# Attention on eight cores: projections fed between the key tiles, with matmuls on row halves

## The chip, the cores and the metric

One Trainium2 chip, all 8 cores, each with the same program on its own 2048 of the 16,384 query tokens and the 4096 tokens of their sequence as keys. No core waits for another. The time is that of the slowest core, in device microseconds. Engines: TensorE (PE, with its weight loads PEld), VectorE (DVE), ScalarE (ACT), GpSimd (POOL) and the queues of transfers on SyncE and GpSimd (SPq, POOLq).

## What is computed

```python
# x [4, 4096, 1024], qkv_w [3072, 1024], 16 heads of 64
x = _layernorm(x)                       # as the kernel has it ahead of the block
qkv = jnp.einsum('bsd,ed->bse', x, qkv_w) + qkv_b
scores = jnp.einsum('bhqe,bhke->bhqk', q, k) * scale      # scale = 1/8
attn = jax.nn.softmax(scores, axis=-1)
out = jnp.einsum('bhqk,bhke->bhqe', attn, v)
out = jnp.einsum('bsd,ed->bse', out, proj_w) + proj_b
```

Then come residuals, norms and a feed-forward part with a router, eight small experts, a shared expert and a refining MLP (`_forward`). That part is the kernel's third stretch and isn't touched.

## The kernel before

Stage A, projections (`pre_tensor` and its like, lines 277 to 578). 32 tiles of 128 tokens are normalised on ScalarE (L524), transposed on TensorE (L345) and put into `XnT` by VectorE (L445). The weights take the same way into `wT`. The tokens go in eight chunks of 512. For each chunk TensorE makes 8 key tiles, in the first four chunks 8 query tiles (L394), and 8 value tiles (L397), each as 8 matmuls of 512 columns over four banks in turn. VectorE or ScalarE adds the bias (L470, L554, L477), squares are summed for a bound on the scores (L370), and keys, queries and values are written to DRAM (`s_kt`, `s_qt`, `s_v`).

Stage B, attention (`att_*`, lines 593 to 792). A head's keys, queries and values come back from DRAM (`load_head`). Keys and queries have a 65th row that carries the softmax shift. A tile u is 128 keys by 512 queries of one head; there are 2048. They go in groups of three: three score matmuls (L706), one exponential of 1536 columns on ScalarE (L755) into one of four buffers `Ab`, three values matmuls (L723) that add up 65 rows in banks 6 and 7, the last row being the sum. TensorE's order is values of group n, scores of group n+4. Scores have two buffers of three banks, so scores of group n+4 wait for exponential n+2. After each half head (64 tiles) VectorE copies the sums out (L777) and TensorE's next values wait for it; the reciprocal of the sums goes through DRAM to be spread over the rows (L779, L783). GpSimd loads the weights of the third stretch meanwhile.

Then the head stage projects the result (L836), and the feed-forward stage follows. A block of instructions starts when all engines have ended the one before.

## Time and profile before

| | |
|---|---|
| median of 2 runs | 2416.82 us (2415.6 to 2418.03) |
| the profiled execution | 2418.26 us, its span 2416.7 |
| spans of the 8 cores | 2400.3 to 2416.7 us |
| PE / PEld busy | 2120.6 / 1053.9 us |
| ACT busy | 1637.3 us |
| DVE busy | 1017.7 us |
| POOL busy | 277.1 us |
| DMA | 256.42 MB, mean 106 GB/s |
| granted TensorE clock, mean | 0.955 of full speed |

Busy times are of one core, the slowest, over the whole span. They count an engine as busy from an instruction's start to its modelled end, and for TensorE these overlap: the time between two starts says what a matmul costs in a stream. A busy share is an average over stages with different limits, so the rows below are taken stage by stage.

### The profile page before, as it was taken

The numbers are of one execution on the slowest core, as the hardware profiler recorded it, in microseconds if no ns is written. First come the engines' busy times: TensorE is split into PE (matmuls) and PEld (weight loads), VectorE is DVE, ScalarE is ACT, GpSimd is POOL, SyncE is SP. The second block draws the span as 40 slices with busy tenths as digits, with TensorE's granted clock in tenths as the row PEclk, the third lists the DMA queues.
The fourth block names the chain that finished last, engine by engine and source line by source line (L and its number), as shares of the span: only waits on it lengthen the run. The fifth ranks groups of instructions, "written<-read, shape, count | busy, mean of one in ns | idle before, by whom it ended". The sixth has DMA issues, their size and how long they took to land. (4 is left out here: it accounts for less than half of the span.)

```text
span 2416.7 us, 35587 instructions; the slowest of 8 cores (2400.3 to 2416.7 us)
## 1 busy us (share of the span) xinstructions
PE 2120.6 (88%) x11253; PEld 1053.9 (44%) x11344; DVE 1017.7 (42%) x1432; ACT 1637.3 (68%) x1832; POOL 277.1 (11%) x317
## 2 busy tenths in 40 slices
PE   4999996999999999999999865888979797989875
PEld 3444442444444444444444433463636363645533
DVE  6433652000001000001000566677595959596870
ACT  1344334999999999999999445656556556655542
POOL 1200000110011110000000230001121202021212
PEclk9999997999999999999999987989999999999988
DMA  8995754333332222222110471023545444363546
GB/s 183 136 161 100 131 73 101 72 75 84 84 78 62 62 62 45 49 45 45 32 32 10 138 244 58 18 80 111 170 140 166 140 131 160 113 200 105 184 157 209
DMA packets 192241, 256.42 MB, mean 106 GB/s; under 512 B 80112, under 2 KB 110832, under 8 KB 191040
## 3 DMA queue, kind: packets, MB, share of 16 engines
q1 hardware_dynamic: 143536, 216.67, 33.6%
q0 software_dynamic: 48528, 37.47, 9.7%
q8 instruction: 101, 1.65, 0.3%
q14 instruction: 76, 0.62, 0.1%
HBM read 228.18 MB, written 50.59 MB: 115 GB/s over the span
## 5 line engine op out<-in xcount | busy, mean ns | idle before, releaser
L755 ACT ACTIVATE Ab<-pf 128x1536 bf16<-128x1536 f32 (+1 forms) x683 | 922.8, 1525 | 21.2 <-PE pf L723 16.9
L706 PE MATMUL pf<-QTa,KTa 65*128 65x512 bf16 x2048 | 556.3, 380 | 29.7 <-DMA QTa<-C 17.6
L723 PE MATMUL pf<-Ab,Vb 128*65 128x512 bf16 x2048 | 554.6, 380 | 10.8 <-DVE Osb L777 10.8
L1257 ACT ACTIVATE T<-pf 128x512 f32<-128x512 f32 x480 | 261.5, 605 | 106.7 <-PE pf L1090 41.6
L723 PEld LDWEIGHTS pf<-Ab,Vb 128*65 128x65 bf16 x2048 | 226.1, 111 | 242.7 <-issue 23.8
L706 PEld LDWEIGHTS pf<-QTa,KTa 65*128 65x128 bf16 x2048 | 160.0, 96 | 336.4 <-issue 246.4
L777 DVE COPY Osb<-pf 65x1024 f32<-65x1024 f32 x32 | 39.1, 1221 | 601.3 <-PE pf L723 601.3
L1153 PE MATMUL pf<-ring,hrT 128*128 128x512 bf16 x510 | 137.8, 396 | 50.3 <-DMA ring<-s_fw 49.3
L394 PE MATMUL pf<-XnT,wT 128*128 128x512 bf16 x748 | 178.2, 382 | 3.3 <-DVE XnT L445 1.3
L1085 PE MATMUL pf<-CW,HL 128*128 128x512 bf16 x458 | 138.6, 412 | 19.5 <-ACT T L1257 17.5
L532 ACT ACTIVATE sqt<-Kst 128x512 bf16<-128x512 bf16 x64 | 40.3, 629 | 155.9 <-DVE Kst L470 144.3
L1090 PE MATMUL pf<-CW,HG 128*128 128x512 bf16 x466 | 134.6, 392 | 0.9
L1001 PE MATMUL pf<-intT,ring 128*128 128x256 bf16 x1024 | 116.2, 275 | 13.3 <-ACT intT L1227 8.4
L783 DVE TENSOR_TENSOR OT<-Osb,rb 64x1024 bf16<-64x1024 f32 x32 | 39.0, 1218 | 192.2 <-DMA rb<-s_rc 192.2
L397 PE MATMUL pf<-wT,XnT 128*128 128x512 bf16 x500 | 114.8, 379 | 1.7 <-DVE wT L445 1.3
L394 PEld LDWEIGHTS pf<-XnT,wT 128*128 128x128 bf16 x768 | 74.4, 98 | 87.8 <-issue 4.8
L1001 PEld LDWEIGHTS pf<-intT,ring 128*128 128x128 bf16 x1024 | 100.2, 99 | 27.6 <-issue 15.5
L1153 PEld LDWEIGHTS pf<-ring,hrT 128*128 128x128 bf16 x512 | 48.9, 99 | 121.6 <-issue 69.3
L1257 ACT ACT_TABLE_LOAD x64 | 82.1, 1283 | 14.9 <-PE pf L1082 14.0
L1597 POOL TENSOR_TENSOR FO<-FO,XB 128x1024 f32<-128x1024 f32 x16 | 70.7, 4420 | 154.1 <-ACT FO L1296 154.1
L1085 PEld LDWEIGHTS pf<-CW,HL 128*128 128x128 bf16 x480 | 48.5, 103 | 87.2 <-issue 42.8
L1210 ACT ACTIVATE hrT<-pf,fb_pp 128x256 bf16<-128x256 f32 x128 | 52.8, 471 | 48.3 <-PE pf L1001 48.2
(228 smaller groups left out, 2483.3 us busy)
## 6 DMA issues: line engine op xcount, KB each, us to landing
ring<-s_fw SPq DMA_DIRECT2D x384, 256.0 KB, 5.0
xt<-xb SPq DMA_DIRECT2D x32, 512.0 KB, 15.5
s_v<-Vst SPq DMA_DIRECT2D x8, 1040.0 KB, 15.7
Vb<-s_v SPq DMA_DIRECT2D x16, 520.0 KB, 7.6
s_kt<-Kst SPq DMA_DIRECT2D x8, 1024.0 KB, 9.4
KTa<-s_kt SPq DMA_DIRECT2D x16, 512.0 KB, 7.0
rb<-s_rc SPq DMA_DIRECT2D x32, 256.0 KB, 4.5
f2f<-fw SPq DMA_DIRECT2D x16, 512.0 KB, 6.6
```

The source lines that it names most:

```text
L394: mm = t.matmul(bank(u % 4), wTv[:, kc, e0:e0 + 128], XnTv[:, c & 1, kc, :], start=kc == 0, stop=kc == 7)
L397: mm = t.matmul(bank(u % 4), XnTv[:, c & 1, kc, (v // 2) * 128:(v // 2 + 1) * 128], wTv[:, kc, 2048 + (v % 2) * 512:2560 + (v % 2) * 512], ...
L706: mm = t.matmul(bank(u % 6), KTa[bi][0:65, kt * 128:(kt + 1) * 128], QTa[bi][0:65, q0:q0 + 512], start=True, stop=True)
L723: mm = t.matmul(bank(6 + hf)[0:65, :], Vbv[:, kt, :], Abuf[n % 4][:, u % 3 * 512:u % 3 * 512 + 512], start=kt == 0, stop=kt == 31)
L755: a.activation(out=Abuf[n % 4][:, 0:w], in_=bank(3 * (n % 2), 3)[:, 0:w], func=AF.Exp, scale=0.125) \
L1001: mm = t.matmul(ps, weights(kc), rhs[kc], start=kc == 0, stop=kc == last)
L1085: t.matmul(ps, HLv[it][:, c, tok], CWv[:, c, cols], start=c == 0, stop=False)
L1090: mm = t.matmul(ps, HGv[it][:, c, tok], CWv[:, c, cols], start=False, stop=c == 3)
L1153: mm = t.matmul(bank(4 + hf), hrTv[:, i, b * 128:(b + 1) * 128], ring[:, base + hf * 512:base + hf * 512 + 512], start=False, stop=i == 15)
L1210: a.activation(out=dst, in_=pf[0:parts, tile_at[n]:tile_at[n] + 256], func=AF.Gelu, bias=bias) \
L1257: a.activation(out=TS[slot][:, hf * 512:(hf + 1) * 512], in_=bank(n % 4), func=func) \
L1597: q.tensor_tensor(FO[B % 2], FO[B % 2], XB, ALU.add)
```

## The change

Stages A and B become one block.

- Ahead of attention only the normalised tokens are made (`XnT` now holds all 4096, evacuated by ScalarE) and head pair 0 is projected. Nothing of keys, queries and values goes to DRAM.
- Attention goes by head pairs j and steps p, 128 steps a pair, 1024 in all. A step is 128 keys by 512 queries for both heads of the pair. Head 0 of a pair has rows 0 to 63 of `Kp` and `Qp`, head 1 rows 64 to 127, so the two score matmuls are on the two row halves of the array (`scores`) and write two banks.
- The values are made as four matmuls of 64 keys each: `values(p, 0)` has rows 0 to 63 for one head beside rows 64 to 127 for the other, `values(p, 1)` crosses them. The two pairs write the same two banks crosswise, so the second waits for TensorE's own end of the first (`t_av1`). Beside each head's 64 value columns stand 64 columns of ones, so the sums come out on 64 rows and need no trip through DRAM.
- The keys, queries and values of head pair j+1 (values two pairs at a time) are projected in pieces of two matmuls of 256 columns, four pieces a step, between the scores and the values. A unit of 16 pieces uses banks 6 and 7, and crosses them at piece 8 (`t_cr`). The next unit waits for its evacuation (`v_e`). Squares for the bound on the scores are made on VectorE and summed by two matmuls (`NK`, `NQ`).
- The score shift is now ScalarE's bias. The exponentials have 1024 columns.
- The expert weights are loaded after the last projection, into the place of `XnT`. The weight tiles of the output projection (`P`) are transposed in the last head pair.

The diff, cut to its core:

```diff
@@ the separate projection stage goes (pre_sync, pre_gpsimd, pre_vector, pre_scalar, pre_tensor)
-                for kc in range(8):
-                    if v < 0:
-                        e0 = 1024 + i * 128 if i < 8 else (i - 8) * 128
-                        mm = t.matmul(bank(u % 4), wTv[:, kc, e0:e0 + 128], XnTv[:, c & 1, kc, :],
-                                      start=kc == 0, stop=kc == 7)
-                    else:
-                        mm = t.matmul(bank(u % 4), XnTv[:, c & 1, kc, (v // 2) * 128:(v // 2 + 1) * 128],
-                                      wTv[:, kc, 2048 + (v % 2) * 512:2560 + (v % 2) * 512],
-                                      start=kc == 0, stop=kc == 7)
-                mm.then_inc(sem["t_u"], 1)
...
@@ att_tensor before
-                mm = t.matmul(bank(u % 6), KTa[bi][0:65, kt * 128:(kt + 1) * 128],
-                              QTa[bi][0:65, q0:q0 + 512], start=True, stop=True)
-            mm.then_inc(sem["t_qk"], 1)
...
-                mm = t.matmul(bank(6 + hf)[0:65, :], Vbv[:, kt, :], Abuf[n % 4][:, u % 3 * 512:u % 3 * 512 + 512],
-                              start=kt == 0, stop=kt == 31)
...
@@ what is projected when
+    def queue_unit(kind, j, i):
+        if kind in ("WK", "WQ", "WV", "P"):
+            weight_order.append(len(units))
+        units.append((kind, j, i))
...
+        queue_unit("K", 0, c)
+        queue_unit("V", 0, 2 * c)
+        queue_unit("NK", 0, c)
+        if c < 4:
+            queue_unit("Q", 0, c)
+        queue_unit("V", 0, 2 * c + 1)
+        if c < 4:
+            queue_unit("NQ", 0, c)
+        first_of.append(len(units))
+    for j in range(7):
+        jv = j // 2 * 2 + 2
+        queue_unit("WK", j + 1, 0)
+        queue_unit("WQ", j + 1, 0)
+        for i in range(13):
+            if i < 12:
+                queue_unit("K" if i < 8 else "Q", j + 1, i % 8)
+            if i in (1, 2) and j % 2 == 0 and jv < 8:
+                queue_unit("WV", jv + i - 1, 0)
+            if 3 <= i < 11 and jv < 8:
+                queue_unit("V", jv, j % 2 * 8 + i - 3)
+            if i >= 1:
+                queue_unit("NK" if i <= 8 else "NQ", j + 1, (i - 1) % 8)
+        first_of.append(len(units))
+    for k in range(8):
+        queue_unit("P", k, 0)
+    unit_no = {u: n for n, u in enumerate(units)}
+    square_no = {u: n for n, u in enumerate(u for u in units if u[0] in ("K", "Q"))}
+    def unit_pieces(n):
+        return 16 if units[n][0] in ("K", "Q", "V") else 1
+    fed = {}
+    def spread(j):
+        at_step = 0
+        for n in range(first_of[8 + j], first_of[9 + j]):
+            for k in range(0, unit_pieces(n), 4):
+                fed[j, at_step] = (n, k, min(k + 4, unit_pieces(n)))
+                at_step += 1
+            if units[n][0] in ("NK", "NQ") and n + 1 < first_of[9 + j]:
+                at_step += 1
+        assert at_step <= 126, at_step
+    for j in range(7):
+        spread(j)
+    for k in range(8):
+        fed[7, 12 * k + 12] = (first_of[15] + k, 0, 1)
@@ att_gpsimd, after the last projection
+        g.wait_ge(sem["t_u"], made(7))
...
+        for k in range(4):
+            load_weights(loaded + k)
+            g.dma_start(out=CWv[:, k, :], in_=ew2.rearrange("e h n -> (e h) n")[k * 128:(k + 1) * 128, :]) \
...
+        load_weights(loaded + 5)
+        for w in range(16):
+            g.dma_start(out=ew1b[:, w * 512:(w + 1) * 512].rearrange("p (e j) -> p e j", e=8),
+                        in_=ew1[:, w * 128:(w + 1) * 128, :].rearrange("e p j -> p e j")) \
@@ att_tensor
+        def piece(n, k):
+            kind, j, i = units[n]
+            if k == 0 and n >= 1:
+                t.wait_ge(sem["v_e"], n)
+            lo, hi = bank(6), bank(7)
...
+            elif kind in ("K", "Q"):
+                c0, kc = (0 if kind == "K" else 128), k % 8
+                if k == 8:
+                    t.wait_ge(sem["t_cr"], cross_no[n] + 1)
+                for r in range(2):
+                    s = (k // 8 + r) % 2
+                    mm = t.matmul((lo, hi)[s][:, 0:256], wkqv[64 * r:64 * r + 64, kc, c0:c0 + 128],
+                                  XnTv[64 * r:64 * r + 64, kc, i * 512 + s * 256:i * 512 + s * 256 + 256],
+                                  start=k == 0, stop=k == 15)
+                if k == 7:
+                    mm.then_inc(sem["t_cr"], 1)
+                if k == 15:
...
+                    s = (k // 8 + r) % 2
+                    mm = t.matmul((lo, hi)[s][:, 0:256],
+                                  XnTv[64 * r:64 * r + 64, kc, i * 256 + s * 128:i * 256 + s * 128 + 128],
+                                  wvv[64 * r:64 * r + 64, kc, :], start=k == 0, stop=k == 15)
...
+                m = square_no[kind[1], j, i]
+                t.wait_ge(sem["v_sq"], m + 1)
+                for r, ps in ((0, lo), (64, hi)):
+                    mm = t.matmul(ps, onesb[r:r + 64, :], sqt[m % 2][r:r + 64, :],
+                                  start=True, stop=True)
...
+        def scores(p):
+            j, qb, kt = p // 128, p // 32 % 4, p % 32
+            if p >= 2:
+                t.wait_ge(sem["a_exp"], p - 1)
+            if p % 128 == 0:
+                t.wait_ge(sem["v_e"], made(j))
+            for a in range(2):
+                mm = t.matmul(bank(2 * (p % 2) + a), Kp[j % 2][64 * a:64 * a + 64, kt * 128:(kt + 1) * 128],
+                              Qp[j % 2][64 * a:64 * a + 64, qb * 512:(qb + 1) * 512], start=True, stop=True)
+            mm.then_inc(sem["t_qk"], 1)
+        def values(p, turn):
+            j, kt = p // 128, p % 32
+            for r in range(2):
+                a = (p + turn + r) % 2
+                mm = t.matmul(bank(4 + a), Vpw[64 * r:64 * r + 64, j % 4, kt, 64 * a:64 * a + 128],
+                              Abuf[p % 4][64 * r:64 * r + 64, a * 512:(a + 1) * 512],
+                              start=kt == 0 and turn == 0, stop=kt == 31 and turn == 1)
+            return mm
+        def values_first(p):
+            t.wait_ge(sem["a_exp"], p + 1)
+            if p % 32 == 0 and p > 0:
+                t.wait_ge(sem["v_s"], p // 32)
+            values(p, 0).then_inc(sem["t_av1"], 1)
+        def values_second(p):
+            t.wait_ge(sem["t_av1"], p + 1)
+            values(p, 1).then_inc(sem["t_av"], 1)
+        t.wait_ge(sem["v_ident"], 1)
+        for c in range(8):
+            if c == 0:
+                for n in range(4):
+                    piece(n, 0)
+            for rt in range(4 * c, 4 * c + 4):
+                token_tile(rt)
+            t.wait_ge(sem["a_tr"], 4 * c + 4)
+            for n in range(max(first_of[c], 4), first_of[c + 1]):
+                for k in range(unit_pieces(n)):
+                    piece(n, k)
+        scores(0)
+        scores(1)
+        for p in range(NP):
+            if p + 2 < NP:
+                scores(p + 2)
+            if (p // 128, p % 128) in fed:
+                n, k0, k1 = fed[p // 128, p % 128]
+                for k in range(k0, k1):
+                    piece(n, k)
+            values_first(p)
+            values_second(p)
@@ att_scalar
+        for p in range(NP):
+            if p % 128 == 0:
+                a.wait_ge(sem["g_ns"], p // 128 + 1)
+            a.wait_ge(sem["t_qk"], p + 1)
+            if p >= 4:
+                a.wait_ge(sem["t_av"], p - 3)
+            a.activation(out=Abuf[p % 4], in_=bank(2 * (p % 2), 2), func=AF.Exp, scale=0.125,
+                         bias=nshift[:, p // 32:p // 32 + 1]).then_inc(sem["a_exp"], 1)
+        a.wait_ge(sem["d_fbias"], 96)
@@ att_vector
+            elif kind in ("K", "Q"):
+                dst = (Kp if kind == "K" else Qp)[j % 2][:, i * 512:(i + 1) * 512]
+                bias = qkvb_pp[:, 8 + j:9 + j] if kind == "K" else qkvb_pp[:, j:j + 1]
+                v.tensor_scalar(dst.rearrange("p (b n) -> p b n", b=2), bank(6, 2).rearrange("p (b n) -> p b n", b=2)[:, :, 0:256], bias,
+                                None, ALU.add) \
+                    .then_inc(sem["v_e"], 1)
+                m = square_no[kind, j, i]
+                if m >= 2:
+                    v.wait_ge(sem["t_u"], square_sum[m - 2] + 1)
+                v.wait_ge(sem["v_e"], n + 1)
+                v.tensor_tensor(sqt[m % 2], dst, dst, ALU.mult).then_inc(sem["v_sq"], 1)
+            elif kind == "V":
+                slots = slice(j % 4, j % 4 + 2)
+                v.tensor_copy(Vpv[:, slots, 2 * i, 0:3:2, :], bank(6)[:, 0:256].rearrange("p (s a c) -> p s a c", s=2, a=2))
+                v.tensor_copy(Vpv[:, slots, 2 * i + 1, 0:3:2, :],
+                              bank(7)[:, 0:256].rearrange("p (s a c) -> p s a c", s=2, a=2)).then_inc(sem["v_e"], 1)
+            else:
+                dst = km[:, 2 * i:2 * i + 2] if kind == "NK" else qm[:, 2 * i:2 * i + 2]
+                v.tensor_reduce(dst, bank(6, 2).rearrange("p (b n) -> p b n", b=2), AX.X, ALU.max).then_inc(sem["v_e"], 1)
+            if kind in ("NK", "NQ") and n == normed(j):
+                v.drain()
+        def lift(s):
+            v.wait_ge(sem["t_av"], 32 * (s + 1))
+            if s > 0:
+                v.wait_ge(sem["v_na"], 2 * s)
+            v.tensor_copy(Ssum, bank(4, 2)).then_inc(sem["v_s"], 1)
+        def invert(s):
+            v.wait_ge(sem["v_s"], s + 1)
+            v.reciprocal(Rec[0:64, :], Ssum[64:128, 0:512]).then_inc(sem["v_r"], 1)
+            v.reciprocal(Rec[64:128, :], Ssum[0:64, 512:1024]).then_inc(sem["v_r"], 1)
+        def scale(s):
+            v.wait_ge(sem["v_r"], 2 * s + 2)
+            v.tensor_tensor(Ssum[0:64, 0:512], Ssum[0:64, 0:512], Rec[0:64, :], ALU.mult).then_inc(sem["v_o"], 1)
+            v.tensor_tensor(Ssum[64:128, 512:1024], Ssum[64:128, 512:1024], Rec[64:128, :], ALU.mult) \
+                .then_inc(sem["v_o"], 1)
...
+        for p in range(NP):
+            if (p // 128, p % 128) in fed:
+                n, k0, k1 = fed[p // 128, p % 128]
+                if k1 == unit_pieces(n):
+                    unit(n)
+            if p >= 32 and p % 32 == 3:
+                invert(p // 32 - 1)
+            if p >= 32 and p % 32 == 6:
+                scale(p // 32 - 1)
+            if p >= 32 and p % 32 == 9:
+                place_out(p // 32 - 1)
+            if p % 32 == 31:
+                lift(p // 32)
```

How it moves instructions, as order prints them. TensorE in attention of before, around a half head's end (`L706` scores, `L723` values):

```order
L706 MATMUL pf<-QTa_99,KTa_97 128x512 [waits a_exp]
L706 MATMUL pf<-QTa_99,KTa_97 128x512 x2
L723 MATMUL pf<-Ab_105,Vb_101 65x512 [waits v_on]
L723 MATMUL pf<-Ab_106,Vb_101 65x512 [waits a_exp]
L723 MATMUL pf<-Ab_106,Vb_101 65x512 x2
L706 MATMUL pf<-QTa_99,KTa_97 128x512 [waits a_exp]
L706 MATMUL pf<-QTa_99,KTa_97 128x512 x2
```

The same place in the changed kernel, where 32 steps end (`L513` scores, `L491` pieces of a values unit, `L521` values):

```order
L513 MATMUL pf<-Qp_76,Kp_74 128x512 [waits a_exp]
L513 MATMUL pf<-Qp_76,Kp_74 128x512
L491 MATMUL pf<-wv,XnT 128x256 [waits v_e]
L491 MATMUL pf<-wv,XnT 128x256 x7
L521 MATMUL pf<-Ab_79,Vp 128x512 [waits a_exp,v_s]
L521 MATMUL pf<-Ab_79,Vp 128x512
L521 MATMUL pf<-Ab_79,Vp 128x512 [waits t_av1]
L521 MATMUL pf<-Ab_79,Vp 128x512
```

Eight matmuls of 256 columns now stand between scores and values, and a wait for TensorE's own semaphore `t_av1` between the two pairs of values. TensorE among the projections of before (`L394` keys or queries, `L397` values, `L370` sums of squares):

```order
L394 MATMUL pf<-XnT,wT 128x512 [waits v_e]
L394 MATMUL pf<-XnT,wT 128x512 x7
L370 MATMUL pf<-sqt,sel 128x512 [waits a_sq]
L397 MATMUL pf<-wT,XnT 128x512 [waits v_e]
L397 MATMUL pf<-wT,XnT 128x512 x7
```

And in the changed kernel, ahead of attention (`L478` keys or queries, `L491` values, `L502` sums of squares):

```order
L478 MATMUL pf<-XnT,wkq 128x256 [waits a_tr,v_e]
L478 MATMUL pf<-XnT,wkq 128x256 x15
L478 MATMUL pf<-XnT,wkq 128x256 [waits t_cr]
L478 MATMUL pf<-XnT,wkq 128x256 x15
L491 MATMUL pf<-wv,XnT 128x256 [waits v_e]
L491 MATMUL pf<-wv,XnT 128x256 x15
L491 MATMUL pf<-wv,XnT 128x256 [waits t_cr]
L491 MATMUL pf<-wv,XnT 128x256 x15
L502 MATMUL pf<-sqt_87,onesb 128x512 [waits v_e,v_sq]
L502 MATMUL pf<-sqt_87,onesb 128x512
```

A unit has 32 matmuls of 256 columns where it had 8 of 512, a wait at its middle, and `v_e` now names the unit just before, where before it was the fourth before. VectorE in attention, changed kernel (before it had only L777, L779 and L783 once per half head):

```order
L664 TENSOR_TENSOR sqt_88<-Kp_75 128x512 [waits t_u,v_e]
L686 COPY Ssum<-pf 128x1024 [waits t_av,v_na]
L667 CAST Vp<-pf 128x2x2x64 [waits t_u]
L668 CAST Vp<-pf 128x2x2x64
L690 RECIPROCAL Rec<-Ssum 64x512 [waits v_s]
L691 RECIPROCAL Rec<-Ssum 64x512
L672 TENSOR_REDUCE km<-pf 128x2 [waits t_u]
L695 TENSOR_TENSOR Ssum<-Ssum,Rec 64x512 [waits v_r]
L696 TENSOR_TENSOR Ssum<-Ssum,Rec 64x512
L657 TENSOR_SCALAR Qp_77<-pf,qkvb_pp 128x512 [waits t_u]
```

The evacuations of the units (L657, L667, L668, L672) now stand in one queue with the lift of the sums (L686) and two reciprocals of 512 columns.

## Rows read from the trace of the kernel before

**Rows 1.** Busy time by stretch (us, count), granted clock, DMA share, GB/s
```profile
0.00:392.10 392.10, 330.37 (x1790) 164.09 (x1825) 194.24 (x331) 129.28 (x184) 30.55 (x50) 0.98 0.79 129
392.10:1350.60 958.50, 928.91 (x4160) 389.96 (x4162) 87.09 (x97) 931.52 (x692) 70.17 (x59) 0.99 0.27 56
```
**Rows 2.** Groups by line: busy us, mean ns of one, idle before it and releaser
```profile
L755 ACT ACTIVATE Ab<-pf 128x1536 bf16<-128x1536 f32 (+1 forms) x683 | 922.8, 1525 | 21.2 <-PE pf L723 16.9 <-PE pf L706 3.9
L706 PE MATMUL pf<-QTa,KTa 65*128 65x512 bf16 x2048 | 556.3, 380 | 29.7 <-DMA QTa<-C 17.6 <-ACT Ab L755 10.5
L723 PE MATMUL pf<-Ab,Vb 128*65 128x512 bf16 x2048 | 554.6, 380 | 10.8 <-DVE Osb L777 10.8
```
**Rows 3.** Timeline of attention: start us, us, engine, line, instruction
```profile
799.57 13.64 ACT L755 ACTIVATE Ab<-pf 128x1536 bf16<-128x1536 f32 x10
...
801.23 0.34 PEld L706 LDWEIGHTS pf<-QTa,KTa 65*128 65x128 bf16 x3 [0.34 <-issue]
801.26 0.81 PE L706 MATMUL pf<-QTa,KTa 65*128 65x512 bf16 x3
...
802.58 0.34 PEld L706 LDWEIGHTS pf<-QTa,KTa 65*128 65x128 bf16 x3 [0.34 <-issue]
```
**Rows 4.** Timeline, three dense stretches of TensorE
```profile
251.39 4.91 PE L394 MATMUL pf<-XnT,wT 128*128 128x512 bf16 x22
...
272.11 0.61 PE L345 MATMUL pf<-identb,xn 128*128 128x128 bf16 x8
...
1455.38 3.66 PE L1001 MATMUL pf<-xfT,ew1b 128*128 128x256 bf16 x32
```
**Rows 5.** Groups by line and a timeline row: narrow instructions
```profile
L1001 PE MATMUL pf<-xfT,ew1b 128*128 128x256 bf16 x256 | 29.3, 273 | 0.0
...
1453.53 0.84 ACT L1210 ACTIVATE h1T<-pf,rb_pp 128x256 bf16<-128x256 f32 x2
```
**Rows 6.** Timeline where a half head ends: who starts after whom
```profile
460.10 0.60 PE L723 MATMUL pf<-Ab,Vb 128*65 128x512 bf16 x2
...
460.87 1.22 DVE L777 COPY Osb<-pf 65x1024 f32<-65x1024 f32 x1 [14.73 <-PE pf L723]
...
462.21 0.57 PEld L723 LDWEIGHTS pf<-Ab,Vb 128*65 128x65 bf16 x4 [1.10 <-issue]
462.24 1.02 PE L723 MATMUL pf<-Ab,Vb 128*65 128x512 bf16 x4 [0.63 <-DVE Osb L777]
462.71 1.45 ACT L755 ACTIVATE Ab<-pf 128x1536 bf16<-128x1536 f32 x1 [0.71 <-PE pf L723]
```
**Rows 7.** Groups by line, VectorE and ScalarE
```profile
L470 DVE TENSOR_SCALAR Kst<-pf,qkvb_pp 128x512 bf16<-128x512 f32 x64 | 46.8, 740 | 27.7 <-PE pf L394 26.1 <-remote 1.2
L477 DVE TENSOR_TENSOR Vst<-pf,vbc 128x512 bf16<-128x512 f32 x64 | 44.3, 693 | 74.8 <-PE pf L397 72.6 <-remote 2.2
L431 DVE BATCH_NORM_STATS2 bst<-xt 128x6 f32<-128x512 f32 x64 | 40.8, 679 | 0.2 <-issue 0.2
L436 DVE BATCH_NORM_AGGREGATE mv<-bst 128x2 f32<-128x12 f32 x32 | 6.7, 209 | 2.8
L779 DVE RECIPROCAL rc<-dn 128x8 f32<-128x8 f32 x32 | 6.5, 203 | 77.2 <-DMA dn<-Osb 77.2
L1386 DVE TENSOR_TENSOR rlh<-rk 128x2 f32<-128x2 f32 x8 | 1.3, 161 | 0.6
L1227 ACT ACTIVATE vT<-pf 128x1024 bf16<-128x1024 bf16 x16 | 16.4, 1023 | 22.0 <-PE pf L1070 21.5
```
**Rows 8.** Timeline of VectorE at attention's end
```profile
1339.95 1.22 DVE L777 COPY Osb<-pf 65x1024 f32<-65x1024 f32 x1 [16.37 <-PE pf L723]
...
1348.72 1.22 DVE L783 TENSOR_TENSOR OT<-Osb,rb 64x1024 bf16<-64x1024 f32 x1 [5.21 <-DMA rb<-s_rc]
```
**Rows 9.** Timeline of ScalarE at the start
```profile
22.92 2.37 ACT L524 ACTIVATE xn<-xt,nm,rs 128x1024 bf16<-128x1024 f32 x2 [0.87 <-DVE nm L441]
```
**Rows 10.** Busy time by stretch, columns as in rows 1
```profile
1400.00:1450.00 50.00, 26.97 (x167) 14.17 (x170) 30.44 (x53) 19.13 (x18) 15.17 (x43) 0.78 0.74 234
1500.00:1600.00 100.00, 77.48 (x457) 43.91 (x463) 74.04 (x102) 60.78 (x102) 0.00 (x0) 0.86 0.08 21
1600.00:2000.00 400.00, 345.76 (x2248) 211.55 (x2268) 285.54 (x393) 236.09 (x412) 59.19 (x42) 0.95 0.46 139
```
**Rows 11.** Timeline of TensorE at the low clock
```profile
399.10 1.49 PE L723 MATMUL pf<-Ab,Vb 128*65 128x512 bf16 x3
400.38 1.49 PE L706 MATMUL pf<-QTa,KTa 65*128 65x512 bf16 x3
```
**Rows 12.** DMA issues: count, KB each, median us to landing
```profile
ew1b<-ew POOLq DMA_DIRECT2D x16, 128.0 KB, 4.4
```

772 lines of the change are left out of this document (287 added, 485 removed).

## The prediction

> **What bounds the kernel now.** I read the busy time by stretch first. Three stretches follow one another: projections to 392.1 us, attention to 1350.6, the rest to 2416.7 [rows 1]. The change rewrites the first two and leaves the third, so the question is what 392.1 and 958.5 us become. In attention the costliest group is ScalarE's exponential, 683 times 1536 columns, nearly always busy; TensorE's two groups are as long but sit under it [rows 2]. The timeline of a quiet stretch shows it: ten exponentials in 13.64 us start (13.64-1.53)/9 = 1.345 us apart, and TensorE's weight loads of the next three scores wait "issue" and come once per exponential [rows 3]. For three tiles of 512 columns TensorE streams 6 x 0.216 = 1.29 us in that 1.345, so it has 0.05 us to spare. ScalarE sets the pace, TensorE is right behind. In the projections TensorE is busy 330 of 392 us [rows 1] and is the bound.
>
> **Prices.** A stream of 22 matmuls of 512 columns takes 4.91 us, so (4.91-0.38)/21 = 0.216 us each. 32 of 256 columns take 3.66, so (3.66-0.27)/31 = 0.109 each, and 8 transposes with their weight loads 0.61, so (0.61-0.23)/7 = 0.054 for a load and a matmul [rows 4]. A matmul of 512 columns lasts 0.380 from start to end, one of 256 0.273 [rows 2, 5]: what follows in the stream doesn't see the difference, what waits for the end does. Handoffs at the warm clock: ScalarE starts 0.09 us after the matmul it waited for (462.24+0.38 to 462.71); VectorE 0.17 after (460.10+0.60 to 460.87); after VectorE's end at 462.09 TensorE's load starts at 462.21 and its matmul 0.03 later, together 0.15 [rows 6]. VectorE: 0.74 us for 512 columns with a bias, 0.69 for 512 with a second tensor, 1.22 for 1024 [rows 7].
>
> **The change, attention.** One step now makes 128 keys x 512 queries for two heads: one pair of score matmuls, one exponential of 1024 columns, two pairs of values matmuls, every matmul on one half of the rows. There are 1024 steps, 128 per head pair.
> ScalarE: 256 columns start 0.84-0.47 = 0.37 apart [rows 5], 1536 columns 1.345; between them 1024 columns come to 0.37+0.76x1.28 = 0.955 us, with two thirds of 1.345, 0.90, as the low bound. That is 918 to 978 us for 1024 steps: hardly a gain against 958.5 even if ScalarE never waits.
> TensorE: no row of before has two row halves side by side. Bounds: a pair costs 0.216 if the halves run together, 0.432 if one after the other. A pair fills as many rows as one 128-row matmul, and a weight load already runs beside a matmul in the timeline [rows 3], so I take 0.216 and keep the other as a rival. The Trainium skill, "TensorE: Matmul & The Clock Gate", section "Measured speedup vs the span model", says row tiles do run at once and adds about 4 ns per tile; no run so far shows it, and the sum by it would be the same but for the 0.055 below.
> The new cost is the fence. The second values pair waits until TensorE's own first pair has ended, so load and stream stop. From the first pair's start to the second's: 0.38 + 0.09 + 0.03 = 0.50 us, where a stream takes 0.216: 0.284 us lost (at least 0.38-0.216 = 0.164, at most 0.31 with the 0.15 handoff). The second half's load comes one load later, 0.055. A bare step: 3 x 0.216 + 0.284 + 0.055 = **0.99 us**, so TensorE and no longer ScalarE sets the pace, even bare.
> Between scores and values now lie the projections of the next head pair: in each of the first six head pairs 80 steps carry four pieces, a piece being a pair of 256 columns, 0.109: 80 x 0.44 = 35.2 us (0.87 a step if the halves don't overlap). This isn't covered, since TensorE is the bound. Beside them 12 norm sums of 0.216 (2.6 us), on average 3 weight transposes of about 1.0 with the change of tile shape on either side (3.0; that shape change isn't in any row, bounds 0.4 and 1.2).
> Waits: there is one pair of banks for all projection units, so a unit's first piece waits for VectorE's evacuation of the one before. A key unit's last piece ends 0.27 after it starts, +0.17+0.74+0.15 = 1.33; TensorE is back after 0.11 + bare step 0.99 + 0.02 = 1.12: stall 0.21, 12 times. A values unit has two copies of 256 (0.43 each): 0.31, 8 times. 5.0 us. After a norm sum a step is left free, which covers its 1.22 reduce. Every 32 steps VectorE lifts 1024 columns before the next values pair may write: 0.38+0.17+1.22+0.15 = 1.92, less 0.89 of scores and pieces: 1.03, 4 times = 4.1 (1.49 each without pieces). Then come two reciprocals of 512 columns. The row has 8 columns in 203 ns against 161 for an operation of two [rows 7]; (203-161)/6 is 7 ns a column, so some 3.1 us each after I take 5.8 (0.69 to 3.7 as bounds). VectorE is away 6.2 us and the next evacuation comes late, on average 2.5 us after I allow for the 5 to 6 us until a unit ends: 4 x 2.5 = 10.
> Head pairs 0 to 5: 126.3+35.2+2.6+3.0+5.0+4.1+10 = 186.2, six are 1117. Pair 6 has no value units: 126.3+21.1+2.6+2.0+2.5+5.0+5.0 = 164.5. Pair 7 has only eight transposes: 126.3+8+6 = 140.3. Sum 1422, and 11 at the end for the last lift, reciprocals and product (before it ended with a DMA round trip of 9 us [rows 8]): **1433 against 958.5, +475**.
>
> **The change, ahead of attention.** Only head pair 0 is projected there: 12 key/query units, 16 value units, 12 norm sums, one pair of banks, so nothing overlaps. A unit: 16 x 0.109 = 1.74, +0.34 for the fence at its middle (the same 0.284+0.055), then 0.16+0.17+0.74+0.15: 3.31; values 3.42; norm sum 0.22+0.16+0.17+1.22+0.15 = 1.92. Four chunks have two of each (17.3), four have 1, 2, 1 (12.1): 118 us. Between chunks VectorE's last statistics come behind the last unit (2 x 0.68 + 0.21, then 0.5 on ScalarE, 0.17 and handoffs: 3.1 us), then ScalarE alone normalises four token tiles and now also evacuates their transposes, 4 x 1.13 + 4 x 1.02 = 8.6 [rows 7, 9]: with 0.15 11.8, seven times = 83. The first chunk starts as before at 22.9 [rows 9] and has the 8.6: 32. TensorE then works about half the time. In the stretch of before where it is busy 27 of 50 us its mean granted clock is 0.78, where 77 of 100 0.86 [rows 10]; at 0.78 the 49 us of streaming grow by 14 (0 to 49). **Sum 247 against 392, -145.**
>
> **DMA and GpSimd.** The transfers that wrote and fetched keys, queries and values are gone; they lay under TensorE and ScalarE and give nothing back. The expert weights now land where the normalised tokens lay, so their loads start only after the last projection, some 182 steps or 190 us before the end. The last 16 of them stand on GpSimd's queue behind the load of the projection weights' tile 7, which waits for step 72 of the last head pair; 56 steps, 59 us, are left. Before each landed 4.4 us after its issue [rows 12]: if they overlap at all this is hidden, one by one it would be 70, 11 us late. I take nothing.
>
> **Sum.** 2418.3 of the profiled execution (span 2416.7), 1.5 us over the median of 2416.8: 2418.3 + 475 - 145 = 2748, and so 2747 by the median.
>
> **Rivals.**
> *The fence is nearly free* (ends on the other side). Place: the wait between the two values pairs, with the reciprocals and evacuations in time. If a semaphore came as early as the stream, a bare step is 0.65 (ScalarE's 0.955 then rules) and a fed one 1.09: 6 x (80 x 1.09 + 48 x 0.955) = 798, 129, 122, lifts 30, end 11, ahead 232 (clock full): 1322 against 1350.6, so 2390, -1.2%; with ScalarE's 0.90 it is 2362, -2.3%. It decides where fence and stalls together are under some 0.05 us a step. For it: nothing; against it: 0.38 in every matmul row [rows 2], of which 0.164 can't be streamed over.
> *The mild case.* Fence 0.164, no late second half (1024 x 0.175 = 179), reciprocals 0.69 (65), full clock (14): 2748-258 = 2490.
> *Row halves don't overlap.* A bare step 6 x 0.216 + 0.284 = 1.58, pieces 0.87: six pairs of 290, 259, 214 = 2213, ahead 296: 3580. For it: no row shows an overlap of two matmuls' streams; against it only the shape of the work. The page named above is against it too.
> *The clock falls in attention.* Cold rows start 0.427 apart and last (1.49-2x0.427) = 0.64 [rows 11]; all of attention cold is 1.61 a bare step, about 3600 in all. Before, dense streams had 1.00 and a stretch with 86% busy 0.95 [rows 10]. More likely a part: a mean of 0.93 costs 7% of some 920 us of streaming, 70 us. I leave that in the range's upper end.
>
> **How the numbers follow.** Main case, TensorE-bound with the fence open, 0.76: its range from half of the mild case's savings (about 2600) to the unknowns the other way (70 clock, 31 fence handoff, 40 for pieces that need 0.12): about 2890. The mild case or near it, over 2466, 0.06. Not overlapping, 0.06; clock deep down, 0.04. Fence free: 0.08, shared 0.05 within 2% and 0.03 faster. A change of 2% is about what a measurement of this kernel tells from none. So faster 0.03, same 0.05, slower 0.92; range 2590 to 2890, which holds some 0.78.
>
> **What would show it.** TensorE's score pairs 0.99 us apart in steps without pieces and about 1.43 with four (right), or ScalarE busy without gaps (fence free). Second values pair 0.50 after the first. Starts of the two halves of a pair apart by under 0.06, not 0.2. Attention from about 247 to 1680. Reciprocals near 3.1 us, with TensorE idle behind VectorE after them. Wrong would be a time under 2466, or pairs at 0.43.

## The result and the profile after

| | before | after |
|---|---|---|
| median | 2416.82 us | 2825.44 us (2 runs, 2824.74 to 2826.15) |
| span of the profiled execution | 2416.7 | 2824.5 |
| start to first score | 392.1 | 286.5 |
| first score to attention's last product | 958.5 | 1474 |
| third stretch | 1066 | 1064 |

The time is 1.168 times that of before (95% interval 1.1643 to 1.1718). The change gains 106 us ahead of attention and loses 515 in it. In two of the experiments below all cores show a lower clock where the edit gives no reason for it (e5 in the third stretch, e9 there and in the last part of attention), so these two are read by stretch.

Busy time by stretch of the changed kernel, columns as in [rows 1]; the third row is what follows attention, 11 us of attention's end with it:

```profile
0.00:286.50 286.50, 135.05 (x1210) 92.25 (x1211) 98.20 (x192) 73.30 (x81) 5.78 (x16) 0.69 0.26 68
286.50:1749.50 1463.00, 1189.77 (x10760) 633.87 (x10760) 573.50 (x614) 1102.54 (x1025) 108.85 (x126) 0.96 0.15 24
1749.50:2824.50 1075.00, 869.09 (x5360) 501.23 (x5360) 747.16 (x1013) 577.48 (x958) 177.61 (x208) 0.91 0.43 142
```

Ahead of attention TensorE is busy less than half the time (135 of 286.5 us) and its mean granted clock is 0.69, where it was 0.98 in [rows 1]. In attention ScalarE is busy 75% (97% before), and the clock is 0.96.

Groups by line of the same kernel (busy us, mean ns | idle before, releaser), from the page:

```profile
L604 ACT ACTIVATE Ab<-pf,nshift 128x1024 bf16<-128x1024 f32 x1024 | 1101.4, 1128 | 375.4 <-PE pf L513 374.7
L521 PE MATMUL pf<-Ab,Vp 64*128 64x512 bf16 x4096 | 825.5, 387 | 182.3 <-DVE Ssum L686 27.2
L513 PE MATMUL pf<-Qp,Kp 64*128 64x512 bf16 x2048 | 411.9, 384 | 2.1 <-ACT Ab L604 1.1
L690 DVE RECIPROCAL Rec<-Ssum 64x512 f32<-64x512 f32 x32 | 107.1, 3347 | 1.2
```

The exponential answers to L755 of [rows 2]: it waited 21 us there and waits 375 here, nearly all of it for score matmuls. TensorE's scores hardly ever wait for ScalarE (1.1 us). The bound has passed from ScalarE to TensorE's own order of work.

TensorE's timeline in a quiet place. From the first scores (L513) to the next is a step without projections, 0.97 us; from there to the third is one with four pieces (L478), 1.41:

```profile
702.74 0.93 PE L521 MATMUL pf<-Ab,Vp 64*128 64x512 bf16 x4
703.49 0.39 PE L513 MATMUL pf<-Qp,Kp 64*128 64x512 bf16 x2
703.71 0.94 PE L521 MATMUL pf<-Ab,Vp 64*128 64x512 bf16 x4
704.46 0.39 PE L513 MATMUL pf<-Qp,Kp 64*128 64x512 bf16 x2
704.68 0.61 PE L478 MATMUL pf<-XnT,wkq 64*128 64x256 bf16 x8
705.11 0.94 PE L521 MATMUL pf<-Ab,Vp 64*128 64x512 bf16 x4
705.87 0.39 PE L513 MATMUL pf<-Qp,Kp 64*128 64x512 bf16 x2
```

Two matmuls on the two row halves last 0.39 us together where one lasts 0.372 to 0.376, so their starts are 0.01 to 0.02 apart. The Trainium skill, "TensorE: Matmul & The Clock Gate", section "Measured speedup vs the span model", has row tiles run at once and adds some 4 ns for each further one; the trace agrees that they run at once, though its 0.01 to 0.02 us is more than that. Four values matmuls take 0.93 to 0.94 from first start to last end: less the 0.39 of a pair, the second pair starts 0.54 to 0.55 after the first, where a stream would take 0.22. That is the fence.

The place where 32 steps end, and the stop that the reciprocals make, VectorE first, then TensorE:

```profile
536.78 0.41 DVE L668 CAST Vp<-pf 128x256 bf16<-128x256 f32 x1
537.22 3.35 DVE L690 RECIPROCAL Rec<-Ssum 64x512 f32<-64x512 f32 x1
540.60 3.35 DVE L691 RECIPROCAL Rec<-Ssum 64x512 f32<-64x512 f32 x1
543.98 1.23 DVE L672 TENSOR_REDUCE km<-pf 128x2 f32<-128x1024 f32 x1
```

```profile
531.57 0.93 PE L521 MATMUL pf<-Ab,Vp 64*128 64x512 bf16 x4 [1.05 <-DVE Ssum L686]
...
539.39 0.39 PE L513 MATMUL pf<-Qp,Kp 64*128 64x512 bf16 x2
545.35 1.03 PE L478 MATMUL pf<-XnT,wkq 64*128 64x256 bf16 x8 [5.57 <-DVE km L672]
546.16 1.41 PE L521 MATMUL pf<-Ab,Vp 64*128 64x512 bf16 x4
547.34 0.66 PE L513 MATMUL pf<-Qp,Kp 64*128 64x512 bf16 x2
```

The lift costs 1.05 us. The norm sum that starts at 537.44 is done at 537.8, but its reduce on VectorE (L672) stands behind two reciprocals of 3.35 us each; the key unit that needs the same banks waits 5.57 us, and scores and values queued behind it wait too. Then the same instructions last 0.66 where they lasted 0.39 and 1.41 where they lasted 0.94: the clock is at its low level, 1.2 GHz, until about 551.9 (granted 0.54 of full speed from 546 to 552, 1.00 from 552 to 558). So the stop costs 5.6 us of idleness and about half of the next 6.

Ahead of attention, a values unit at the high clock, then a key unit at the low one and the values unit that follows it:

```profile
136.49 2.25 PE L491 MATMUL pf<-wv,XnT 64*128 64x256 bf16 x32 [1.01 <-DVE Qp L657]
...
153.84 3.93 PE L478 MATMUL pf<-XnT,wkq 64*128 64x256 bf16 x32 [1.37 <-ACT XnT L582]
158.78 1.89 PE L491 MATMUL pf<-wv,XnT 64*128 64x256 bf16 x16 [1.01 <-DVE Kp L657]
```

From the key unit to the next takes 158.78-153.84 = 4.94 us. Each waits for the evacuation of the last, a mean of 0.64 of the full clock is granted in the stretch 100 to 200, and 32 matmuls last 3.93 where they last 2.25 at the high level.

The first key unit starts only at 48.87. What stands ahead of it, VectorE's first evacuation of a weight tile and then TensorE:

```profile
29.32 0.69 DVE L653 COPY wkq<-pf 128x1024 bf16<-128x1024 bf16 x1
...
30.26 1.01 PE L469 MATMUL pf<-identb,wst 128*128 128x128 bf16 x8 [16.45 <-DVE wkq L653]
...
40.08 1.01 PE L469 MATMUL pf<-identb,wst 128*128 128x128 bf16 x8 [6.75 <-DMA wst<-qkv_w]
...
40.89 1.91 PE L456 MATMUL pf<-identb,xn 128*128 128x128 bf16 x16
```

Four weight tiles (L469) are transposed ahead of the first tokens (L456). The second waits 16.45 us for VectorE to take the first out of its bank, the fourth 6.75 us for the load of its weights, and the tokens stand behind them in TensorE's queue.

### The profile page after: what moved, and what is told of

Read it like the earlier page. It is cut to its first block and busy times, and to the rows that moved or that the text cites. A ratio compares the mean times of both kernels' runs of the same rounds, so it can differ in the third digit from the quotient of the medians.

```text
span 2824.5 us, 50746 instructions; the slowest of 8 cores (2810.8 to 2824.5 us)
## 1 busy us (share of the span) xinstructions
PE 2193.9 (78%) x17328; PEld 1227.4 (43%) x17328; DVE 1418.9 (50%) x1819; ACT 1753.3 (62%) x2063; POOL 292.2 (10%) x350
## 5 line engine op out<-in xcount | busy, mean ns | idle before, releaser
L604 ACT ACTIVATE Ab<-pf,nshift 128x1024 bf16<-128x1024 f32 x1024 | 1101.4, 1128 | 375.4 <-PE pf L513 374.7
L521 PE MATMUL pf<-Ab,Vp 64*128 64x512 bf16 x4096 | 825.5, 387 | 182.3 <-DVE Ssum L686 27.2
L521 PEld LDWEIGHTS pf<-Ab,Vp 64*128 64x128 bf16 x4096 | 252.5, 94 | 590.5 <-issue 583.8
L513 PE MATMUL pf<-Qp,Kp 64*128 64x512 bf16 x2048 | 411.9, 384 | 2.1 <-ACT Ab L604 1.1
L478 PE MATMUL pf<-XnT,wkq 64*128 64x256 bf16 x3072 | 260.8, 294 | 63.3 <-DVE km L672 40.5
L478 PEld LDWEIGHTS pf<-XnT,wkq 64*128 64x128 bf16 x3072 | 182.1, 101 | 121.0 <-issue 86.1
L657 DVE TENSOR_SCALAR Kp<-pf,qkvb_pp 128x512 bf16<-128x512 f32 x64 | 48.1, 751 | 344.3 <-PE pf L478 344.1
L491 PE MATMUL pf<-wv,XnT 64*128 64x256 bf16 x2048 | 171.6, 296 | 32.6 <-DVE Qp L657 12.8
L686 DVE COPY Ssum<-pf 128x1024 f32<-128x1024 f32 x32 | 39.2, 1224 | 240.3 <-PE pf L521 240.0
L491 PEld LDWEIGHTS pf<-wv,XnT 64*128 64x128 bf16 x2048 | 117.4, 102 | 82.5 <-issue 63.9
L513 PEld LDWEIGHTS pf<-Qp,Kp 64*128 64x128 bf16 x2048 | 128.2, 93 | 36.4 <-issue 9.6
L370 POOL TENSOR_TENSOR nsq<-nsq,phalf 128x4 f32<-128x4 f32 x8 | 8.7, 1082 | 1243.8 <-DVE nsq L680 1243.8
L667 DVE CAST Vp<-pf 128x256 bf16<-128x256 f32 x64 | 27.2, 425 | 217.2 <-PE pf L491 217.1
L690 DVE RECIPROCAL Rec<-Ssum 64x512 f32<-64x512 f32 x32 | 107.1, 3347 | 1.2
L691 DVE RECIPROCAL Rec<-Ssum 64x512 f32<-64x512 f32 x32 | 107.1, 3346 | 1.0
```

Of the source, the lines that this page charges most:

```text
L478: mm = t.matmul((lo, hi)[s][:, 0:256], wkqv[64 * r:64 * r + 64, kc, c0:c0 + 128], XnTv[64 * r:64 * r + 64, kc, i * 512 + s * 256:i * 512 + ...
L491: mm = t.matmul((lo, hi)[s][:, 0:256], XnTv[64 * r:64 * r + 64, kc, i * 256 + s * 128:i * 256 + s * 128 + 128], wvv[64 * r:64 * r + 64, kc ...
L513: mm = t.matmul(bank(2 * (p % 2) + a), Kp[j % 2][64 * a:64 * a + 64, kt * 128:(kt + 1) * 128], Qp[j % 2][64 * a:64 * a + 64, qb * 512:(qb ...
L521: mm = t.matmul(bank(4 + a), Vpw[64 * r:64 * r + 64, j % 4, kt, 64 * a:64 * a + 128], Abuf[p % 4][64 * r:64 * r + 64, a * 512:(a + 1) * 51 ...
L604: a.activation(out=Abuf[p % 4], in_=bank(2 * (p % 2), 2), func=AF.Exp, scale=0.125, bias=nshift[:, p // 32:p // 32 + 1]).then_inc(sem["a_e ...
L690: v.reciprocal(Rec[0:64, :], Ssum[64:128, 0:512]).then_inc(sem["v_r"], 1)
```

## The experiments

Theory after the result: TensorE's times per step hold at the full clock, and the 78 us between forecast and result are the low clock that follows TensorE's waits, ahead of attention and behind the reciprocals. Rivals: the projections' steps cost more than was priced, the fence costs more, or ScalarE is a second bound. "Attention" below is first to last score, 286.5 to 1746.5 = 1460 us in the changed kernel.

**e1: no fence.** Each half writes its own bank both times, so nothing crosses. One half of the wanted products is left out, the other is counted twice.

```diff
-                a = (p + turn + r) % 2
+                a = r
...
-            t.wait_ge(sem["t_av1"], p + 1)
```

> The changed kernel without the fence: the second values pair is not crossed (each row half keeps its own bank), so nothing waits for TensorE's own end. This leaves half of the values products out and counts the other half twice. Theory (the fence costs 0.33 us a step, the step with pieces goes from 1.41 to 1.08, the bare one from 0.97 to what ScalarE allows, 0.93): 528 x 0.33 + 96 norm and transpose steps x 0.2 + 400 x 0.04 = about 210 us, so 2615. Rival (the time goes to row halves that overlap badly or to VectorE, the fence only fills gaps): less than 60 us, over 2765.

Measured: 2692.28 us, 133 less; attention 284.5 to 1609.4, 1325. From the timeline:

```profile
500.46 0.62 PE L478 MATMUL pf<-XnT,wkq 64*128 64x256 bf16 x8
501.55 0.62 PE L478 MATMUL pf<-XnT,wkq 64*128 64x256 bf16 x8
503.17 0.61 PE L491 MATMUL pf<-wv,XnT 64*128 64x256 bf16 x8 [0.36 <-DVE Kp L656]
...
509.73 0.39 PE L502 MATMUL pf<-sqt,onesb 64*128 64x512 bf16 x2 [0.82 <-DVE Vp L667]
...
517.63 1.04 PE L478 MATMUL pf<-XnT,wkq 64*128 64x256 bf16 x8 [6.22 <-DVE km L671]
```

A fed step (one with pieces) falls from 1.41 to 1.08 us, which would be 174 us for all 528. In a long run a bare step gains nothing: it goes from 0.97 to ScalarE's own 1.005. Summed by kind of step from the trace, fed steps gain 115 us, bare ones 28, those with transposes 9, and those with a norm sum lose 16. What the fed steps lack of the 174 went mostly to waits behind VectorE, for units (0.36, 0.82) and reciprocals (6.22 instead of 5.57), since TensorE now arrives earlier at each: its idle time ahead of units and norm sums in attention is 175 us where it was 89. The expected figure was 77 us too low because it kept the waits as they were.

**e2: projections between the two values pairs**, so that the fence has work over it; the output is whole.

```diff
                 scores(p + 2)
+            values_first(p)
             if (p // 128, p % 128) in fed:
...
-            values_first(p)
             values_second(p)
```

> The changed kernel with the four pieces between the two values pairs instead of ahead of them, so the pair's end is waited for under the pieces. Theory: the 528 steps with pieces lose 0.33 each, bare steps stay at 0.97: 175 to 190 us, so 2635 to 2650. Rival (pieces wait longer for VectorE there, so the wait only moves): under 60 us.

Measured: 2729.77, 96 less, attention 281.5 to 1640.2, 1359. A fed step is 1.08 again, as without a fence, so the pieces hide the wait wholly, although both pairs still cross. In the stretch of attention TensorE's idle time behind the lift rises from 27.2 to 48.8 us, ahead of norm sums from 33.7 to 70.0, of values units from 10.4 to 27.6, and of keys and queries from 44.6 to 57.5. Of the 174 us the fed steps keep 119, and those with a norm sum lose 15. The expectation was 80 to 95 us too low, as in e1.

**e3: the scores between them as well** (`values_first` ahead of `scores`), so that bare steps are covered too.

> The changed kernel in the order first values pair, scores, pieces, second values pair. Theory: as with the pieces alone between, and bare steps are covered too by 0.216 of scores, so ScalarE's 0.93 rules them: 2620, 15 to 20 under the version with the pieces alone. Rival: ScalarE gets its scores 0.2 us later in each step and starves in bare steps, so it is no better than, or worse than, the version with pieces alone.

Measured: 2739.07, 9 more than e2: no better, as the rival had it. Bare steps had nothing to gain: in a long run they go at ScalarE's 1.005, not at the 0.93 that was expected, and all of them together take 391 us where e2's take 393. Fed steps take 27 us more. That ScalarE gets its scores 0.2 us later is the likely reason, but no run isolates it. The expectation was 119 us too low.

**e4: no reciprocals.** They are replaced by a multiply-add of the same tiles that writes a constant: the division by the sums is left out.

```diff
-            v.reciprocal(Rec[0:64, :], Ssum[64:128, 0:512]).then_inc(sem["v_r"], 1)
-            v.reciprocal(Rec[64:128, :], Ssum[0:64, 512:1024]).then_inc(sem["v_r"], 1)
+            v.tensor_scalar(Rec[0:64, :], Ssum[64:128, 0:512], 0.0, 1e-27, ALU.mult, ALU.add).then_inc(sem["v_r"], 1)
+            v.tensor_scalar(Rec[64:128, :], Ssum[0:64, 512:1024], 0.0, 1e-27, ALU.mult, ALU.add).then_inc(sem["v_r"], 1)
```

> The changed kernel with each reciprocal of 512 columns (3.35 us) replaced by a multiply and add that writes a constant (about 0.5 us): the division by the sums is left out. Theory: VectorE's absence of 6.7 us makes TensorE idle up to 5.6 us and then run some 6 us at half clock; 28 such places give 2.5 to 3 us idle on average and 2 us or more of slow clock: 100 to 140 us less, about 2700, and attention's mean clock goes from 0.96 to 0.99 or more. Rival (my prediction's smaller 2.5 us for six head pairs, no clock part): 55 to 65 us less, clock stays at 0.96.

Measured: 2715.68, 110 less, attention 1352.7, 107 less. Groups in the stretch of attention, of the changed kernel and then of e4:

```profile
L478 PE MATMUL pf<-XnT,wkq 64*128 64x256 bf16 x2688 | 216.8, 279 | 44.6 <-DVE km L672 34.6 <-DVE Kp L657 9.9
L491 PE MATMUL pf<-wv,XnT 64*128 64x256 bf16 x1536 | 121.3, 275 | 10.4 <-DVE Qp L657 8.8
L502 PE MATMUL pf<-sqt,onesb 64*128 64x512 bf16 x168 | 34.6, 398 | 33.7 <-DVE Qp L657 13.1 <-DVE Vp L668 7.6 <-DVE Kp L657 3.0
```

```profile
L478 PE MATMUL pf<-XnT,wkq 64*128 64x256 bf16 x2688 | 207.3, 270 | 1.6 <-DVE km L672 1.3
L491 PE MATMUL pf<-wv,XnT 64*128 64x256 bf16 x1536 | 118.6, 270 | 1.6
L502 PE MATMUL pf<-sqt,onesb 64*128 64x512 bf16 x168 | 33.0, 379 | 12.2 <-DVE wv L653 1.4 <-issue 0.6 <-DVE Vp L668 0.5
```

Idle time ahead of units falls by 43.0+8.8+21.5 = 73 us. The other 107-73 = 34 are put down to the clock, which is 0.99 and 1.00 here in 285 to 700 and 700 to 1300, where it was 0.95 and 0.96. TensorE's busy time agrees: it falls by 37 us for the same matmuls of L521, L513 and the three groups above. So the stop comes in two parts: 73 us against the 65 that the prediction had for it, and 34 that it had as no term.

**e5: two pairs of banks in turn ahead of attention** (4, 5 and 6, 7), so that a unit waits for the one before the last.

```diff
+    def base(n):
+        return 4 if n < first_of[8] and n % 2 else 6
...
-                t.wait_ge(sem["v_e"], n)
-            lo, hi = bank(6), bank(7)
+                t.wait_ge(sem["v_e"], n - 1 if n < first_of[8] else n)
+            lo, hi = bank(base(n)), bank(base(n) + 1)
```

> The changed kernel with two pairs of banks taken in turn for the units ahead of attention (attention itself unchanged), so a unit no longer waits for the evacuation of the one before. Theory (ahead of attention TensorE waits in every unit for VectorE, and these waits also keep its clock low, 0.69): the first scores start at about 235 us instead of 286, mean clock there over 0.75, total about 2775. Rival (ScalarE's normalising between chunks and the low clock set that stretch, the waits inside a chunk don't): first scores after 270.

Measured: first score at 233.6 instead of 286.5, 53 us earlier; attention as before (233.6 to 1691.9, 1458). The total of 2860.15 can't be set beside the others (its third stretch takes 1153 us, where all others but e9 have 1058 to 1074). The 53 us come in three parts. The first key unit starts at 40.5 instead of 48.9, since two weight tiles can be transposed before the first is taken out: 8. The 28 units, each from its first start to its last end, sum to 82 us instead of 98, as more of their matmuls have the high clock: 16. What is left, some 29, are the waits for evacuation between units.

**e6: the reciprocals in eight pieces** of 128 columns at every second step, with the evacuations between them.

```diff
-            if p >= 32 and p % 32 == 3:
-                invert(p // 32 - 1)
-            if p >= 32 and p % 32 == 6:
+            if p >= 32 and 3 <= p % 32 < 19 and p % 2:
+                invert(p // 32 - 1, [(p % 32 - 3) // 2])
+            if p >= 32 and p % 32 == 21:
```

> The changed kernel with the two reciprocals of 512 columns cut into eight of 128, one every second step. Theory (it is VectorE's absence of 6.7 us in one piece that stops TensorE, the 28 stops each followed by slow clock, and not the amount of its work): most of the gain of the run without reciprocals, 85 to 105 us less, about 2730, clock in attention 0.99. Rival (VectorE's total work in attention is what delays evacuations): under 40 us less.

Measured: 2725.52, 100 less, attention 1358.7. Busy time in stretches of attention, columns as in [rows 1], of e4 and then of e6:

```profile
700.00:1300.00 600.00, 515.18 (x5038) 288.49 (x5032) 185.22 (x294) 474.75 (x437) 33.88 (x36) 1.00 0.10 18
```

```profile
700.00:1300.00 600.00, 513.45 (x5006) 285.51 (x5006) 273.48 (x377) 472.00 (x435) 33.57 (x36) 1.00 0.10 18
```

VectorE does 88 us more in e6 than in e4 and TensorE doesn't see it: both have the full clock. What cost 100 us is that VectorE was away in one piece, not how much it had to do.

**e7: no fence, and an exponential without a bias column.** As e1; the exponential also loses its shift and gets another scale, so its values are meaningless.

```diff
-            a.activation(out=Abuf[p % 4], in_=bank(2 * (p % 2), 2), func=AF.Exp, scale=0.125,
-                         bias=nshift[:, p // 32:p // 32 + 1]).then_inc(sem["a_exp"], 1)
+            a.activation(out=Abuf[p % 4], in_=bank(2 * (p % 2), 2), func=AF.Exp, scale=0.001).then_inc(sem["a_exp"], 1)
```

> The kernel without the fence, and the exponential also without its bias column (another scale keeps it finite): half of the values products are left out as in the run without the fence, and the softmax shift too. Read is the distance of exponentials in the bare steps of the last head pair, 1.005 us with bias. Theory (the bias read adds to each instruction): 0.92 to 0.96. Rival (1.005 is what 1024 columns cost on ScalarE in any case, and my interpolation of 0.955 was off): 1.00. Total within 20 us of the 2690 of the run without the fence in either case.

Measured: 2672.8, 20 less than e1. A long run of exponentials of e7, and one of the changed kernel:

```profile
1565.23 26.69 ACT L603 ACTIVATE Ab<-pf 128x1024 bf16<-128x1024 f32 x29 [0.74 <-PE pf L513]
```

```profile
1719.11 21.22 ACT L604 ACTIVATE Ab<-pf,nshift 128x1024 bf16<-128x1024 f32 x21 [1.13 <-PE pf L513]
```

One lasts 1.05 without and 1.13 with the bias, so they start (26.69-1.05)/28 = 0.916 and (21.22-1.13)/20 = 1.005 us apart. So the column costs 0.09 us an exponential; the scale changed with it, but is a plain number in both. The prediction's 0.955 lay between two rows of before, exponentials of 1536 columns without such a column and a Gelu of 256 columns with one (`rb_pp`), so it held only a part of this cost. 1024 x 1.005 = 1029 us is more than the whole attention of before, 958.5. With ScalarE busy without a gap the changed form would still be slower there.

**e8: e2, e5 and e6 together.**

> Pieces between the two values pairs, two pairs of banks ahead of attention, reciprocals in eight parts, nothing left out. Single gains were 95 us for the pieces, about 110 for the reciprocals, some 50 for the banks. Theory (TensorE's waits for VectorE and the low clock behind them ate half of what hiding the fence gives, so the three together give more than their sum): steps with pieces at 1.08, about 2450 to 2510. Rival (gains only add): 2570 to 2600. Before is 2417: faster than that only if stalls vanish altogether, as 1024 exponentials alone take 1024 x 1.005 = 1029 against the 958.5 that attention had.

Measured: 2542.72 to 2544.99, 1.052 times before (1.0489 to 1.055). The gain of 281 us is more than the 96+100+53 = 249 of its parts and less than the theory's, which was 33 us too low at the least: first score 233.0, attention 1227. The clock is 1.00 and 0.99 in attention. What is left are waits behind the lift (48.6 us) and of the norm sums (38.4) that shorter steps uncover, and ScalarE waits 151 us where it waited 375.

**e9: both scores on rows 0 to 63.** Head 1's scores are then those of head 0.

```diff
-                mm = t.matmul(bank(2 * (p % 2) + a), Kp[j % 2][64 * a:64 * a + 64, kt * 128:(kt + 1) * 128],
-                              Qp[j % 2][64 * a:64 * a + 64, qb * 512:(qb + 1) * 512], start=True, stop=True)
+                mm = t.matmul(bank(2 * (p % 2) + a), Kp[j % 2][0:64, kt * 128:(kt + 1) * 128],
+                              Qp[j % 2][0:64, qb * 512:(qb + 1) * 512], start=True, stop=True)
```

> The changed kernel with both score matmuls of a step on rows 0 to 63 (head 1's scores are left out, head 0's made twice), so this pair can't run side by side. Theory (row halves overlap fully in the changed kernel): the two starts go from 0.01 us apart to 0.216, and each of the 1024 steps grows by 0.2: 205 us more, about 3030. Rival (halves overlap only in part, and the queue hides the rest): less than 120 us more.

Measured: attention 285.3 to 2063.6, 318 us longer. The total of 3183.3 holds a third stretch of 1103 us at a granted clock of 0.86. From the timeline, a bare step and the next:

```profile
602.32 0.37 PE L513 MATMUL pf<-Qp,Kp 64*128 64x512 bf16 x1
602.36 0.39 PE L521 MATMUL pf<-Ab,Vp 64*128 64x512 bf16 x1
602.54 0.37 PE L513 MATMUL pf<-Qp,Kp 64*128 64x512 bf16 x1
602.75 0.38 PE L521 MATMUL pf<-Ab,Vp 64*128 64x512 bf16 x1
...
603.50 0.37 PE L513 MATMUL pf<-Qp,Kp 64*128 64x512 bf16 x1
603.54 0.39 PE L478 MATMUL pf<-XnT,wkq 64*128 64x256 bf16 x2
603.72 0.37 PE L513 MATMUL pf<-Qp,Kp 64*128 64x512 bf16 x1
```

The scores now start 0.22 apart instead of 0.01, and a step takes 1.18 bare and 1.62 fed, each 0.21 longer: one full stream. So the halves overlap fully in the changed kernel. 1024 x 0.21 = 215 of the 318 us are explained by it. The rest lies at the end of attention: from 1685 to 2063.6 the granted clock is 0.56 and 193 exponentials take 378.6 us, 1.96 each, where 1.18 a step would make 228. These 151 us more, less some 37 that the longer steps hide of the waits ahead of units and norm sums (89 us before, 52 here), give 329 with the 215, against 318 measured.

**e10: an even feed.** As e8, with units of 16 pieces cut 4, 3, 3, 3, 3 over up to 120 steps, which should bring each step to ScalarE's 1.005.

```diff
-            for k in range(0, unit_pieces(n), 4):
-                fed[j, at_step] = (n, k, min(k + 4, unit_pieces(n)))
+            cuts = [0, 4, 7, 10, 13, 16] if unit_pieces(n) == 16 else [0, 1]
+            for k in range(len(cuts) - 1):
+                fed[j, at_step] = (n, cuts[k], cuts[k + 1])
```

> The combined version with the pieces spread more evenly: a unit of 16 pieces over five steps (4, 3, 3, 3, 3) in place of four steps of 4, fewer free steps. Theory (attention is 1024 exponentials of 1.005 us wherever TensorE needs less in a step; four pieces make a step 1.08, three 0.97): nearly all steps go to ScalarE's 1.005, and VectorE has more time for each unit. Attention 1080 to 1130 against the 1242 of the combined version: 2390 to 2440. Rival (what is left in the combined version are waits for VectorE at each unit and each 32 steps, which spreading doesn't touch): over 2490.

Measured: 2580.5 to 2586.5 (1.0689, 1.0672 to 1.0706), 40 more than e8 and 140 or more over the expectation; attention 232.5 to 1506.9, 1274. The timeline tells why:

```profile
600.50 0.83 PE L485 MATMUL pf<-XnT,wkq 64*128 64x256 bf16 x6
...
601.80 0.51 PE L485 MATMUL pf<-XnT,wkq 64*128 64x256 bf16 x6
```

The unit has a fence of its own at piece 8 (`t_cr`). With cuts at 4, 8, 12 it fell between two steps and lay under values and scores; the cut at 7 puts it inside a step, where six matmuls take 0.83 instead of 0.51. For 132 units of 16 pieces that is 132 x 0.33 = 43 of the 47 us by which attention is longer than in e8. Spreading the pieces gained nothing beside it: the idle time ahead of units and norm sums, which the expectation's rival had in mind, is 122 us instead of 68 (some 21 of them inside the fence), and ScalarE waits 212 us.

**e11: as e10, and VectorE evacuates the transposed tokens** in place of ScalarE ahead of attention.

> As the evenly fed version, and ahead of attention VectorE instead of ScalarE takes the transposed tokens out of their banks (0.69 us a tile against 1.02, beside ScalarE's 1.13 of normalising). Theory: between two chunks 3 us less, 8 times, so first scores at 205 to 212 us instead of 233 and 20 to 28 us less in all. Rival (VectorE's own statistics and evacuations set the chunk): under 8 us.

Measured: 2562.6 to 2568.7 (1.0612, 1.0589 to 1.0635); the first score comes at 214.2 instead of 232.5. ScalarE's evacuations stood on the path there, as the prediction had it; they were worth 18 us there, a little less than the 20 to 28 expected.

**e12: as e11, with cuts [0, 4, 8, 11, 14, 16]**, the fence between two steps again, and the pieces ahead of both values pairs in the first step of each 32, where values wait for the lift.

```diff
-            cuts = [0, 4, 7, 10, 13, 16] if unit_pieces(n) == 16 else [0, 1]
+            cuts = [0, 4, 8, 11, 14, 16] if unit_pieces(n) == 16 else [0, 1]
...
-            values_first(p)
+            if p % 32 > 0:
+                values_first(p)
...
+            if p % 32 == 0:
+                values_first(p)
             values_second(p)
```

> As the evenly fed version with VectorE's turns, with the unit cut at its own fence (4, 4, 3, 3, 2 pieces in place of 4, 3, 3, 3, 3), and in the first step of every 32 the pieces go ahead of the values, under the wait for the lift. Theory (the third step of each unit held pieces 7, 8 and 9 with the wait for the crossed banks inside, 0.33 us that shows as 0.83 for six matmuls in place of 0.51; 152 units in attention): 50 us, and some 10 for the lifts: 2500 to 2515. Rival (ScalarE's 1.005 sets those steps anyhow, the 0.33 is hidden): 2550 to 2565. Against the combined version's 2543: faster by 1.5% or level.

Measured: 2512.64 and 2514.53, about 52 less than e11; attention 214.2 to 1436.2, 1222. The cut accounts for the larger part: a step with the fence inside took 1.30 us in e11 and takes 0.98 here, 132 times (the expectation wrote 152), less the dearer second step, which has four pieces now. The idle time behind the lift falls from 47.7 to 34.5 us. Against e8 attention is 5 us shorter, so the even feed is worth next to nothing.

```profile
605.30 0.51 PE L485 MATMUL pf<-XnT,wkq 64*128 64x256 bf16 x6
...
608.66 0.61 PE L498 MATMUL pf<-wv,XnT 64*128 64x256 bf16 x8 [0.26 <-DVE Kp L659]
...
611.04 0.39 PE L528 MATMUL pf<-Ab,Vp 64*128 64x512 bf16 x2 [0.89 <-DVE Ssum L688]
```

It is the fastest form found of the changed kernel, 312 us under it and still 4% over before. It saves 178 us ahead of attention, but its attention takes 277 more: its first score comes at 214.2 against 392.1, and with a like third stretch 2513.0-214.2-1064 = 1235 are left for attention against 958.5. 1029 of these are ScalarE's own, the rest waits for the lift and for units.

## Why the prediction was right, and where it was off

The forecast of 2747 us was 78 too low; the result lies in the range, and on the side that held 0.92. What the forecast rested on, a TensorE that is held up by its own fence and pays for every piece, is what the runs show. Of the 78 us, 41 are in attention and 39.5 ahead of it, and the third stretch gives 2 back. By its steps:

- **Bare and fed step: right.** 0.97 against 0.99, 1.41 against 1.43. In long runs of bare steps ScalarE's 1.005 takes over.
- **Fence: right.** 0.54 to 0.55 from first to second values pair against 0.50; e1 and e2 show that it, and not the crossing or the pieces, separates 1.41 from 1.08.
- **Row halves side by side: right** (e9). The late second half of 0.055 was too dear: it is 0.01 to 0.02, which makes up for most of the fence's 0.05.
- **ScalarE's exponential: too low**, 1.005 against 0.955, by the bias column (e7). It cost little here because TensorE is slower, but it is the floor under every repair. The working writes 0.37+0.76x1.28, where the 768 columns between 256 and 1024 make it 0.37+0.76x0.768; its 0.955 is right. Likewise half of the mild case's 258 us gives 2619, not about 2600, for the range's low end.
- **Waits for units and the lift: right.** At 701.90 and 707.76 of e6, where no reciprocal disturbs, the next values and norm units start 0.21 and 0.32 late against 0.21 and 0.31; the lift costs 1.05 against 1.03.
- **Reciprocals: right in idle time, off in clock.** 3.35 against 3.1 us each, 73 against 65 us of stops (e4). "I leave that in the range's upper end", said of the clock, is the step that failed: it is a term of 34 us, that follows stops which the prediction had itself worked out (2.5 us on average; the one shown is 5.6). 8+34 = 42 are nearly the 41 by which attention's 1474 is over 1433. That it comes out so closely is in part luck: fed and bare steps were each priced 0.01 to 0.02 us too dear, some 14 us in all, and something of that size, which no run isolates, lies on the other side.
- **Ahead of attention: wrong in two terms.** 286.5 against 247. "The first chunk starts as before at 22.9 and has the 8.6: 32" failed: the first key unit starts at 48.9, 17 us later, because the four weight tiles ahead of the tokens wait for one bank that VectorE empties late and for the last tile's load. The other term is the clock. The working took a mean of 0.78 and 14 us; granted were 0.69, and 0.64 from 100 to 200. A unit lasts 2.25 at the high level, as the sum had it (1.74+0.34+0.16), and 3.93 at the low one; all 28 sum to 98 us in the trace instead of 63, 35 more, 21 of which the working lacked. 17+21 = 38 of the 39.5 are found.
- **DMA, GpSimd and the third stretch: right.** 1064 against 1066 us, although the expert weights come late.

The rivals: a free fence, the mild case and halves that don't overlap all fell by the timeline, and attention stayed well off the low clock. The Trainium skill, "TensorEngine Tiling (Array Packing)", section "Gotcha 1: PSUM Pressure", has row tiles kept from one bank at the same time, with the synchronising left to software; the fence is that, and the price that this kernel pays for it is the 0.33 us in each step with pieces, where nothing covers it. No run here crosses the banks without the wait.

## What to carry to other kernels

A wait for an engine's own last result costs its whole length unless independent work stands in the queue behind it: here 528 steps lost 0.33 us each for pieces that were at hand and stood on the wrong side, and one cut at piece 7 instead of 8 brought such a wait back. Break long operations on a shared helper engine into pieces before making them cheaper, and price each stop of TensorE twice, as idle time and as the slow clock behind it. When a repair takes time off every step, look first at which engine takes over and at the waits that it uncovers: the expectations of e1, e2 and e3 were too good by 77 to 119 us, and that of e10 by 140, in good part for want of that. And look at what a stage's first tile has to wait for: a new order of loads and evacuations at the start cost 17 us here that no price per unit could show.

## What the runs showed of the hardware that was not expected

- A bias column adds 0.09 us to an exponential of 1024 columns (0.916 to 1.005 between starts).
- A reciprocal of 64x512 takes 3.35 us, 6.5 ns a column; the product of two tensors of the same shape takes 0.69.
- The row halves are fed apart. In e9 a values matmul starts at 602.36 and a piece at 603.54, before the second score, at 602.54 and 603.72, that stands ahead of them in the program and waits for the busy half. The wait for the pair's end still holds: the other matmul of the pair starts at 602.75 and lasts 0.38, and the next values start at 603.28.
- After the stop of 5.6 us that ends at 545.35 TensorE's rows show the low level until 551.9, busy nearly all the time, and then the high one.
